# Residual added by TensorE, normalisation scale folded into the turn, one eviction on ScalarE, first output half issued earlier

**Trace summary.** How to read it: one execution, slowest core, us unless ns; L and a number is a source line. 1 busy time by engine, 2 the same in 40 slices (tenths; PEclk the granted TensorE clock), 3 DMA queues, 4 the chain that set the end, 5 groups by cost and what they waited for, 6 DMA issues and landing times.

```text
span 292.2 us, 5195 instructions; the slowest of 8 cores (290.0 to 292.2 us)
## 1 busy us (share of the span) xinstructions
PE 237.2 (81%) x1770; PEld 198.0 (68%) x1770; DVE 180.4 (62%) x469; ACT 139.2 (48%) x405; POOL 27.3 (9%) x68
## 2 busy tenths in 40 slices
PE   2997689759999999974584998998966976799486
PEld 1765468539999999753462886787954754579375
DVE  2465589666778667577668983424563664599510
ACT  2381179425444454367514992435460280378411
POOL 0002100020000000012113440101001001000000
PEclk9997799856999999997576555799999797599859
DMA  6999999772399999994000000000000000000000
GB/s 138 260 242 335 295 332 309 262 208 85 128 276 259 293 331 317 301 305 168 2 0 1 1 1 2 1 2 0 0 2 0 2 1 0 0 3 2 0 0 18
DMA packets 23033, 35.67 MB, mean 122 GB/s; under 512 B 1960, under 2 KB 19568, under 8 KB 22384
## 3 DMA queue, kind: packets, MB, share of 16 engines
q1 hardware_dynamic: 23008, 35.35, 40.4%
HBM read 35.23 MB, written 0.11 MB: 121 GB/s over the span
## 4 chain that ended last, share of the span: by engine, by line
PE 55%; DVE 14%; ACT 13%; issue 11%; POOL 2%; DMA 2%; SPq 1%; DVEq 0%; ACTq 0%; POOLq 0%
PE ring L759 11%; PE ring L600 9%; ACT P L875 8%; PE attn_out L770 7%; PE turned L682 5%; PE ring L738 4%; PE ring L659 4%; PE attn_out L745 3%; ACT P L885 2%; PE attn_out L718 2%; ACT P_turned L896 2%; DVE P_turned L1196 2%; PE ring L667 2%; DMA attn_w<-in_L_xattn_sa_wq_dram 2%; DVE negm L1169 2%
## 5 line engine op out<-in xcount | busy, mean ns | idle before, releaser
L682 PE MATMUL turned<-ident,P 112*125 112x112 f32 (+1 forms) x208 | 41.9, 324 | 5.7 <-ACT P L885 2.8
L682 PEld LDWEIGHTS turned<-ident,P 112*125 112x125 f32 (+1 forms) x208 | 33.2, 207 | 15.6 <-DVE P_turned L1196 5.6
L875 ACT ACTIVATE P<-ring,negm 112x112 f32<-112x112 f32 (+1 forms) x80 | 34.8, 449 | 17.4 <-DVE negm L1169 16.7
L1169 DVE TENSOR_REDUCE negm<-ring 112x1 f32<-112x375 f32 (+1 forms) x44 | 24.5, 560 | 11.2 <-PE ring L667 5.6
L1196 DVE TENSOR_TENSOR P_turned<-turned,P_turned 125x336 f16<-125x336 f32 (+1 forms) x44 | 23.4, 532 | 7.4 <-ACT P_turned L896 7.4
L659 PE MATMUL ring<-keys_context_plain,keys_self 128*112 128x375 f16 x96 | 23.9, 369 | 3.9 <-DVE keys_self L1115 3.5
L759 PEld LDWEIGHTS ring<-hT,late_w 128*128 128x128 f32 x192 | 26.0, 210 | 0.2
L759 PE MATMUL ring<-hT,late_w 128*128 128x112 f32 x192 | 25.7, 292 | 0.0
L976 POOL TENSOR_TENSOR nrm<-nrm,neghalf 112x1 f32<-112x1 f32 x11 | 6.3, 569 | 198.9 <-DVE nrm L1041 198.9
L896 ACT ACTIVATE P_turned<-turned 125x336 f16<-125x336 f32 (+1 forms) x44 | 21.1, 479 | 2.4 <-PE turned L682 2.1
L875 ACT ACTIVATE P<-ring,negm,dmul 112x112 f32<-112x112 f32 (+1 forms) x32 | 17.6, 561 | 7.0 <-POOL negm L984 7.0
(11 more groups left out here) (182 smaller groups left out, 481.2 us busy)
## 6 DMA issues: line engine op xcount, KB each, us to landing
late_w<-in_L_xattn_e_w_dram SPq DMA_DIRECT2D x12, 1024.0 KB, 12.2
ff_w<-in_L_xattn_e_w_dram SPq DMA_DIRECT2D x2, 1024.0 KB, 15.9
attn_w<-in_L_xattn_e_w_dram SPq DMA_DIRECT2D x2, 1024.0 KB, 7.2
late_w<-in_L_xattn_wkv_dram SPq DMA_DIRECT2D x1, 2048.0 KB, 10.9
ff_w<-in_L_xattn_ff_w_dram SPq DMA_DIRECT2D x1, 2048.0 KB, 11.0
rows<-in_rows_dram SPq DMA_DIRECT2D x1, 1680.0 KB, 14.5
ff_w<-in_L_xattn_ff_w_dram SPq DMA_DIRECT2D x1, 1024.0 KB, 14.8
attn_w<-in_L_xattn_wq_dram SPq DMA_DIRECT2D x1, 1024.0 KB, 11.4
```

Of the source, the lines that this page charges most:

```text
L682: last = pe.transpose(TP[j % 2][0:w, i * T:(i + 1) * T], P[0:T, j % NP, i * w:(i + 1) * w], ident[0:T, 0:T])
L875: last = act.activation(P[0:T, j % NP, cs], frm[0:T, cs], ACT.Exp, bias=negm[:, j % 4, i:i + 1], scale=scale, accum_out=sums[:, parity(L), ...
L1169: dve.tensor_reduce(negm[:, j % 4, 0:L.per], src, AX.X, ALU.max, negate=True).then_inc(s["max_done"], 1)
```

**Timings so far.**

| what | value |
|---|---|
| median of three runs | 294.22 us (293.99 to 294.51) |
| the profiled execution | 294.05 us, span of its slowest core 292.2 us |
| busy share of PE / VectorE / ScalarE / GpSimd | 81% / 62% / 48% / 9% |
| chain that ended last: PE / VectorE / ScalarE / issue | 55% / 14% / 13% / 11% |
| mean granted clock of TensorE, eight cores | 0.841 to 0.864 |

**Computes.**

```
# L0: post-norm          (attention is causal self or cross, 16 heads of 16)
x = ln1(x + attn_self(x));  x = ln2(x + attn_cross(x, ctx))
x = ln3(x + moe(x))                                  # 8 experts, gelu, top 2
# L1: pre-norm, quantised attention
x = x + attn_self(ln1(x));  x = x + attn_cross(ln2(x), ctx);  x = x + (a * gelu(g)) @ w2 + b2
# L2: pre-norm, 16 heads of 64
x = x + attn_wide(ln(x)) @ wo + bo
# L3: pre-norm
x = x + attn_self(ln1(x));  x = x + attn_cross(ln2(x), ctx);  x = x + gelu(ln3(x) @ w1 + b1) @ w2 + b2
def ln(x, g, b): return (x - mean(x)) * rsqrt(var(x) + 1e-5) * g + b
```

**Modification.**

- A new step `rx` lets PE add `xb` into the bank of the output: a matmul of the identity with xb (112 x 256, float32). In the attention blocks it stands ahead of the last `fin`; in cross and wide ones it adds to the bank that `wh` opened, in plain self-attention ones it opens the bank. In the feed-forward blocks it stands ahead of the third hidden tile and opens `Y`.
- In plain self-attention blocks `wh` now stands ahead of the last `fin` and `tro` instead of behind them.
- VectorE's add that wrote x is gone. The next `ln` reads the bank itself. Where the next block needs x again as residual, ScalarE copies it from the bank after the statistics; the bank is released by the subtraction of the mean.
- xn holds x minus the mean only. VectorE makes `diag` (112 x 112) of the identity times the reciprocal deviation, and the turn is a float32 matmul of xn with diag.
- The second of the two evictions to hT is ScalarE's.
- In the two blocks where the normalised x is itself the residual, VectorE makes it whole in a further step ahead of GpSimd's.

```
-    return out + [x for f in fill for x in f] + [("fin", L, 1), ("tro", L, 1)] + ([] if L.cross or L.wide else [("wh", L)]) + [("wo", L)]
+    out += [x for f in fill for x in f] + [("rx", L)] + ([] if L.cross or L.wide else [("wh", L)])
+    return out + [("fin", L, 1), ("tro", L, 1), ("wo", L)]
...
     for m in range(FT + 2):
+        if m == 2:
+            out.append(("rx", L))
...
+        def x_of(L):
+            B = BEFORE.get(L.name)
+            if B in (None, ROUTE, L0LN):
+                return x[:]
+            return (ring_bank(("wo", B.name)) if "o" in B.w else Y[0])[0:T, 0:D]
+        def x_mark(L):
+            B = BEFORE[L.name]
+            if B in (ROUTE, L0LN):
+                return None
+            return ring_mark(("wo", B.name)) if "o" in B.w else s["y_free"]
...   # PE
-                        pe.transpose(to[:, 0:T], src[:, kt * 128:(kt + 1) * 128], ident[0:T, 0:T]).then_inc(s["ring_full"], 1)
+                        if kind == "trx" and L.pre:
+                            pe.matmul(to[:, 0:T], xn[:, kt * 128:(kt + 1) * 128], diag[:], start=True, stop=True
+                                      ).then_inc(s["ring_full"], 1)
...
+                    elif kind == "rx":
+                        pe.wait_ge(s["xb_done"], plan.xb["xb", L.name] + 1)
+                        if "o" in L.w:
+                            key = ("wo", L.name)
+                            opens = not (L.cross or L.wide)
+                            if opens:
+                                wait_bank(pe, key)
+                            pe.matmul(ring_bank(key)[0:T, 0:D], ident[0:T, 0:T], xb[:], start=opens, stop=False)
+                        else:
+                            pe.matmul(Y[0][0:T, 0:D], ident[0:T, 0:T], xb[:], start=True, stop=False)
...   # ScalarE
+                    elif kind == "trx" and L.pre and a[0] == 1:
+                        wait_full(act, key)
+                        act.activation(hT[:, 1, :], frm[:, 0:T], ACT.Identity, bias=col(L.pre[1], 1), scale=col(L.pre[0], 1)
+                                       ).then_inc(ring_mark(key), 1)
+                    elif kind == "ln" and x_mark(L) and not L.replace:
+                        act.wait_ge(s["stat_read"], plan.norm[key] + 1)
+                        act.activation(x[:], x_of(L), ACT.Copy).then_inc(s["x_copied"], 1)
...   # VectorE
+                        if x_mark(L) and not L.replace:
+                            wait_copied(dve, L)
+                        ins = dve.tensor_scalar(xn[:], src, mean, None, ALU.subtract)
+                        if x_mark(L):
+                            ins.then_inc(x_mark(L), 1)
                         dve.wait_ge(s["rstd_done"], i + 1)
-                            dve.tensor_scalar(dst[:], src[:], mv[:, slot, 0:1], r[:, 1:2], ALU.subtract, ALU.mult
-                                              ).then_inc(s["xn_done"], 1)
+                        dve.tensor_scalar(diag[:], ident[0:T, 0:T], rstd, None, ALU.mult).then_inc(s["xn_done"], 1)
...
-                    elif kind == "wo":
-                        wait_full(dve, key)
-                        dve.wait_ge(s["xb_done"], plan.xb["xb", L.name] + 1)
-                        dve.tensor_tensor(x[:], frm[0:T, 0:D], xb[:], ALU.add).then_inc(ring_mark(key), 1)
-                    elif kind == "fx":
+                    elif kind == "xb" and L.replace:
+                        dve.tensor_scalar(xb[:], xn[:], nrm[:, 0, 1:2], None, ALU.mult).then_inc(s["xn_whole"], 1)
+                    elif kind == "fx" and L is L3FF:
                         dve.wait_ge(s["y_full"], plan.y[key] + 1)
-                        dve.wait_ge(s["xb_done"], plan.xb["xb", L.name] + 1)
-                        dve.tensor_tensor(x[:], Y[0][0:T, 0:D], xb[:], ALU.add).then_inc(s["y_free"], 1)
+                        dve.tensor_copy(x[:], Y[0][0:T, 0:D]).then_inc(s["y_free"], 1)
```

More of the change, by code:

```diff
@@ L248, in __init__ @@
         self.normed = self.order(lambda k, L: k == "ln")
+        self.whole = self.order(lambda k, L: k == "xb" and L.replace)
         self.xb = self.order(lambda k, L: k == "xb")
@@ L267, in __init__ @@
         self.fin = self.order(lambda k, L: k == "fin")
+        self.copied = self.order(lambda k, L: k == "ln" and not L.replace and BEFORE[L.name] not in (ROUTE, L0LN))
         self.inverse = self.order(lambda k, L: k == "rs")
@@ L363, in network @@
         x, xb, xn = sb("x", [T, D]), sb("xb", [T, D]), sb("xn", [T, D])
+        diag = sb("diag", [T, T])
         hT = sb("hT", [128, KT, T])
@@ L415, in network @@
             "ident_in", "cols_in", "half_in", "x_in", "ctx_in", "ctok_in", "rows_in", "route_in", "tables_done", "rows_done", "pad_done",
-            "ring_full", "xb_done", "pool_chain", "dve_chain", "act_chain", "stat_done", "rstd_done", "xn_done", "ctok_normed",
+            "ring_full", "xb_done", "pool_chain", "dve_chain", "act_chain", "stat_read", "stat_done", "x_copied", "rstd_done", "xn_done", "xn_whole", "ctok_normed",
             "part_done", "clipped", "int_done", "int_act", "q_masked", "max_done", "rq_done", "rc_done", "whole_max", "scaled_dve",
@@ L449, in wait_x, with wait_copied @@
                 eng.wait_ge(s["y_free"], plan.y["ew", "moe", E - 1] + 1)
-            else:
[L451 to L457, removed]
+            elif B is L0LN:
+                eng.wait_ge(s["xn_done"], plan.normed["ln", B.name] + 1)
+            elif "o" in B.w:
+                wait_full(eng, ("wo", B.name))
+            else:
+                eng.wait_ge(s["y_full"], plan.y["fx", B.name] + 1)
+        def x_of(L):
+            B = BEFORE.get(L.name)
+            if B in (None, ROUTE, L0LN):
+                return x[:]
+            return (ring_bank(("wo", B.name)) if "o" in B.w else Y[0])[0:T, 0:D]
+        def wait_copied(eng, L):
+            eng.wait_ge(s["x_copied"], plan.copied["ln", L.name] + 1)
+        def x_mark(L):
[3 more added lines that the diff above has]
+            return ring_mark(("wo", B.name)) if "o" in B.w else s["y_free"]
         def wait_hT(eng, L, kind="trx"):
@@ L586, in _ @@
                         kt, = a
-                        pe.transpose(to[:, 0:T], src[:, kt * 128:(kt + 1) * 128], ident[0:T, 0:T]).then_inc(s["ring_full"], 1)
+                        if kind == "trx" and L.pre:
+                            pe.matmul(to[:, 0:T], xn[:, kt * 128:(kt + 1) * 128], diag[:], start=True, stop=True
+                                      ).then_inc(s["ring_full"], 1)
+                        else:
+                            pe.transpose(to[:, 0:T], src[:, kt * 128:(kt + 1) * 128], ident[0:T, 0:T]).then_inc(s["ring_full"], 1)
+                    elif kind == "rx":
[6 more added lines that the diff above has]
+                            pe.matmul(ring_bank(key)[0:T, 0:D], ident[0:T, 0:T], xb[:], start=opens, stop=False)
+                        else:
+                            pe.matmul(Y[0][0:T, 0:D], ident[0:T, 0:T], xb[:], start=True, stop=False)
                     elif kind in ("q", "k", "k2", "fg", "fa"):
@@ L737, in _ @@
                         for kt in range(half * nk // 2, (half + 1) * nk // 2):
-                            last = pe.matmul(to[0:T, 0:D], OT[:, kt, :], wtile(L.w["o"], kt, 0, D), start=kt == 0, stop=kt == nk - 1)
+                            last = pe.matmul(to[0:T, 0:D], OT[:, kt, :], wtile(L.w["o"], kt, 0, D),
+                                             start=kt == 0 and (L.cross or L.wide), stop=kt == nk - 1)
                         if half:
@@ L744, in _ @@
                         wait_weight(pe, L.w["w2"])
-                        last = pe.matmul(Y[0][0:T, 0:D], hid[:, 0, m, :], wtile(L.w["w2"], m, 0, D), start=m == 0, stop=m == FT - 1)
+                        last = pe.matmul(Y[0][0:T, 0:D], hid[:, 0, m, :], wtile(L.w["w2"], m, 0, D), start=False, stop=m == FT - 1)
                         if m == FT - 1:
@@ L960, in _ @@
                     elif kind == "xb" and L.replace:
-                        pool.wait_ge(s["xn_done"], plan.normed["ln", L.name] + 1)
-                        link(pool.tensor_tensor(xb[:], xn[:], row(L.pre[0]), ALU.mult))
+                        pool.wait_ge(s["xn_whole"], plan.whole["xb", L.name] + 1)
+                        link(pool.tensor_tensor(xb[:], xb[:], row(L.pre[0]), ALU.mult))
                         pool.tensor_tensor(xb[:], xb[:], row(L.pre[1]), ALU.add).then_inc(s["xb_done"], 1)
@@ L968, in _ @@
                             pool.wait_ge(s["xn_done"], plan.normed["ln", L.name] + 1)
+                            if x_mark(L):
+                                wait_copied(pool, L)
                         else:
@@ L1032, in _ @@
                         i, slot = plan.norm[key], kind == "cl"
-                        src, dst = (ctok, ctok) if slot else (x, xn)
                         if slot:
                             dve.wait_ge(s["ctok_in"], 16)
+                            src = ctok[:]
                         else:
                             wait_x(dve, L)
```

(26 more changed lines are left out.)

**Estimate beforehand.** The prediction took a serial chain from second head half to eviction to bound the kernel between blocks, and streaming engines inside them. Costs of 3.7 us against gains of 3.5 us gave 294.5 us, range 292.0 to 296.6.

**After the run.** The edit cost 2.5% of the run time.

The changed kernel takes 301.87 us (median of four runs, 300.26 to 304.17) against 294.28 us before (median of four): 1.0253 times, 95% interval 1.0221 to 1.0286. It is slower by 7.6 us. The profiled execution took 300.26 us, the span of its slowest core 298.3 us.

The account below looks back on a forecast made before the run.

Parts of the forecast that it names:

- The second eviction runs beside the first: At the turn of x into hT, ScalarE's eviction overlaps VectorE's; float32 turns of two records take most of that back.
- The moved half: Self-attention ends: residual and half, 1.7 us at low clock, delay the end 0.8 us, 0.4 at full clock; 2.0 us for three.
- The gain per entry: Where PE waits for x between blocks: 0.55 us saved at each of six entries, 3.3 us in sum.
- The part that was said to be taken back by the turns: At block entries, float32 matmul turns of two records each take back most of the overlapped evictions' gain; no separate size.
- Ahead of L1ff nothing is gained: Entry to L1's feed-forward block: PE works until it can turn without a wait, so no 0.55 us gain there.
- The other side: Block ends and behind: busier PE gets full clock instead of 0.50, halving costs, 292.3 us; faster by over 0.2% had 0.37.

**Why the prediction was wrong.**

The forecast was 294.5 us, 0.2 to 0.4 us over the kernel before, with a range up to 296.6 us. Measured were 301.87 us against 294.28.

**The main cause.** Two of the change's parts make the loss, and they are about equal: the second eviction of the turned x on ScalarE, and the first output half of the self-attention blocks ahead of the last turn. With both evictions on VectorE again the changed kernel took 298.27 us, with the output half behind the last turn again 298.18 us, and with both of these undone 294.89 us, 1.0015 times before with an interval that holds 1. All that the change does besides (residual added by PE, statistics read from the output bank, diagonal turns) is worth, by that interval, between a gain of 0.7 us and a loss of 1.5 us together.

**"The second eviction runs beside the first" failed.** The prediction counted the eviction's move to ScalarE as a small gain and asked only whether it overlaps with VectorE's. It didn't look at what stands behind it in ScalarE's program. ScalarE takes its instructions in order: at the start of the experts the eviction waited 3.72 us for PE, and 2 us of weight preparation, done before in that very gap, started 4.53 us after the output projection instead of 0.37 us. The expert stage grew from 61.69 to 63.15 us, and with the eviction back on VectorE it was 62.27 us. In L1's feed-forward block the same order makes PE wait for a ring bank; the eviction is worth 0.45 us there, by cores at the same clock (20.48 against 20.03 us at 0.89). Put alone into the kernel before, the eviction made it 1.9 us slower (295.91 us, 1.0050 to 1.0083 times). These two stages give 1.3 us of the 3.6 us that the whole kernel gets back with it; the rest came with other clocks in further stages and with the slowest core, and its cause is open.

**The moved half: the step was nearly right, the price of it for the kernel was not.** The prediction said that residual and half, 1.7 us at the low clock, don't fit in the 0.5 us that PE has free ahead of the last turn, and that the end of such a block comes 0.8 us later at the low clock and 0.4 us at full clock, 2.0 us for three blocks. At the end of L3's self-attention the two took 1.88 us before the turn. From the last attention matmul to the next statistics the low clock gives 3.18 us before, of which 0.46 us are for VectorE's add, and 3.73 us (L1) and 3.79 us (L3) in the changed kernel: 1.0 and 1.1 us later without the add. At full clock it is 2.50 and 2.27 us, 0.2 us later. With the half back behind the turn the low clock gives 2.96 us. These ends add up to some 2.3 us, near the forecast, but with the half back the kernel's time fell by 3.7 us. The surplus lies in later stages that got another clock and in the slowest core.

**The gain per entry was too large.** The prediction had 0.55 us at six entries, from the end of one block to the first projection of the next. Measured are 0.43 us at full clock (3.42 to 2.99 us into L2's attention and into L3's self-attention) and 0.27 us at the low clock (3.55 to 3.28 us into L3's cross-attention and its feed-forward block). The part that was said to be taken back by the turns is larger at the low clock: with transposes in place of the diagonal turns it is 3.10 us there.

**"Ahead of L1ff nothing is gained" missed a loss.** L1ff is L1's feed-forward block, where PE was said to turn without a wait. The first tile of the projection, which followed the gap work by 0.77 us, follows it by 0.98 us, and the second by 2.10 us on six cores where it was 1.35 to 1.55 us on seven. The whole block grew by 1.2 us at a mean clock of 0.90 (19.3 to 20.48 us). Of this the eviction makes 0.45 us, the diagonal turns 0.33 us (20.03 to 19.70 us when they are undone as well), and 0.4 us stays with the residual and the rest of the change, for which the prediction had 0.4 to 0.6 us.

**The other side happened only in part.** The prediction's rival was that a busier PE gets a better clock at the ends of the blocks and behind them and wins 2 us. The mean granted clock over the cores did rise, from 0.849 to 0.857 in the profiled runs, and at the end of the first self-attention block four cores had the full clock instead of one. At the end of L1's self-attention all eight stayed at 0.50. The kernel got slower all the same: the expert stage lost its 1.46 us at a clock of 0.92 before and 0.93 after, and the slowest core had a mean clock of 0.833, lower than any core before (0.841).

**The slowest core.** The prediction treated all cores alike. In the four timed runs of the changed kernel the median core took 295.5 to 297.2 us and the slowest 2.9 to 5.1 us more; in 24 runs of the kernel before the median core took 290.0 to 291.9 us, with the slowest less than 2 us over it in 21 of them. Roughly a third of the 7.6 us is this spread. It comes with the change; why the cores' clocks part further wasn't isolated. A hint is L2's attention, which ran at full clock on all eight cores before and with the eviction alone, while in each of the six kernels that keep the residual on PE one to five cores lost part of it, for up to 2.6 us; there is one profiled execution of each. With evictions, half and turns all undone the median core was as fast as before (290.7 against 291.0 us) while the kernel stayed 1.0055 times slower (1.0028 to 1.0082).

**What to carry to other kernels.**

Before a step is moved to an idle engine, look at what stands behind it in that engine's program: an in-order engine that waits for the new step no longer does the independent work that used to fill the gap, and here 0.45 us of eviction cost 1.3 us in two stages and 3.6 us of kernel time. An accumulating matmul that can run at any time belongs where the engine would otherwise wait for the last link of the chain, not ahead of the turn that starts that link. Where the slowest of several cores is timed and TensorE's clock switches, compare the median core too, and a stage only between cores at the same clock: L1's feed-forward block took 19.23 us instead of 20.48 when the eviction went back, but at the same clock only 0.45 us of these 1.25 were the eviction's.

**What the runs showed of the hardware.**

With one program on all of them, cores part by whole steps when some are granted the low clock in a stage where the others are not. L2's attention block was at 1.00 on all eight cores before. In the changed kernel two cores fell for part of it and took 25.05 and 24.97 us for the stage instead of 22.49; with the evictions and the output half undone it was five cores, 24.14 to 25.03 us. The busy time of two cores of the changed kernel over that stage, first the one that fell, then one that did not (PE, PEld, DVE, ACT, POOL, PEclk; each line is an answer for its own core):

```profile
204.40:229.50 25.10, 21.86 (x159) 18.52 (x159) 11.41 (x26) 10.16 (x44) 1.28 (x2) 0.86 0.00 1
```

```profile
204.40:226.90 22.50, 18.92 (x159) 16.26 (x159) 11.31 (x25) 10.17 (x44) 1.28 (x2) 1.00 0.00 1
```

The same 159 matmul records keep PE busy 21.86 us at a clock of 0.86 and 18.92 us at 1.00.

A float32 matmul over 256 columns takes 0.43 us at the full clock (four records of two matmuls in 0.87 us in the chain of L1's feed-forward block) and 0.86 us at the low one (four records in 1.71 us just ahead of that block). The Trainium skill, page "FP8 and Floating Point Precision", section "TensorE Precision Notes", puts true float32 at four passes through the array; four times 256 columns at 2.4 GHz are 0.43 us, as an estimate from that page, and the trace agrees.
